# First attention pass: heads in pairs in the two row halves of TensorE, each pair of score products followed by its own masks

## The diff under test

The four groups are taken as two pairs: one group of a pair in rows 0 to 63, the other in rows 64 to 127, each with its own PSUM bank. A round has 22 steps. In each, TensorE issues the score products of both halves alternately, then both masks, then the transposed products of both halves, then their masks. The next scores wait for both maxima of the step before, the next transposed products for both exponentials. The transposed units lag 15 of 22 steps. The operands go to three slots of four heads for each half, used in rotation. The pipeline over the sequences has five stages in place of three, and the steps of the other work are redistributed; the output projections go two blocks to a bank, and the denominators have a buffer of their own (`l_t`).

```diff
-KS_ROWS = P - 1
-M_ROW = P - 1
+HALF = P // 2
+KS_ROWS = HALF - 1
...
-STEPS = HG * UNITS
-LAG = UNITS + 6
-PROBS_AT = [sum(4 * (S - k * P) for k in range(kb)) for kb in range(NT + 1)]
-PROBS = PROBS_AT[NT]
+PAIRS = HG // 2
+STEPS = PAIRS * UNITS
+LAG = UNITS + 4
+PROBS = 2 * 4 * S + 2 * 4 * 3 * P
+SLOTS = 3
...
-    q_st, k_st = sb("q_st", [P, H, S], F32R), sb("k_st", [P, H, S], F32R)
-    v_aug = sb("v_aug", [P, 2, NT, H, 2 * DK])
+    q_st, k_st = sb("q_st", [P, 4 * SLOTS, S], F32R), sb("k_st", [P, 4 * SLOTS, S], F32R)
+    v_aug = sb("v_aug", [P, 3, NT, H, 2 * DK])
...
+    QK, V, E_T, W_OUT, X_T = (2, 4, 6, 8), (3, 5, 7, 9), (10, 11, 13, 14), (18, 19), (20, 21)
+    MAX_ROWS = (UNITS + 1, 1)
+    STATS, COMBINE, NORM = (10, 13), 14, (17, 18)
+    DIVIDE_LATE, DIVIDE_EARLY = (13, 17, 20, 21), (2, 4, 8, 10)
+    SPLIT, KEEP = (2, 12), (6, 16)
...
+    def slot(b, pair):
+        return 4 * ((PAIRS * b + pair) % SLOTS)
...
-            def restack(b, g):
-
-                rows, heads = slice(4 * DK * (g % 2), 4 * DK * (g % 2 + 1)), slice(4 * g, 4 * g + 4)
+            def restack(b, pair):
+
+                first = slot(b, pair)
                 for r in range(PRODUCTS):
-                    for st, parts, blk in ((q_st, Q_PARTS, g // 2), (k_st, K_PARTS, ND + g // 2)):
-                        sp.dma_start(st[r:P:8, heads, :].bitcast(F32),
-                                     (e_hi, e_lo)[parts[r]][rows, blk, :].bitcast(F32)).then_inc(stacked[g].sem, 16)
+                    for st, parts, blk in ((q_st, Q_PARTS, pair), (k_st, K_PARTS, ND + pair)):
+                        sp.dma_start(st[r:P:4, first:first + 4, :].bitcast(F32),
+                                     (e_hi, e_lo)[parts[r]][:, blk, :].bitcast(F32)).then_inc(stacked[pair].sem, 16)
...
+                        pair, (width, h, heads) = s // UNITS, UNIT[s % UNITS]
+                        for u in range(2):
+                            dve.wait_ge(score_done.sem, score_done.at(b, 2 * s + u + 1))
+                            first = 8 * pair + 4 * u + h
+                            dve.tensor_reduce(neg_max[:, width - 1, first:first + heads],
+                                              ps[:, S_BANK + u, 0:heads * width * P]
+                                              .rearrange("p (h n) -> p h n", h=heads), AX.X, ALU.max,
+                                              negate=True).then_inc(max_done.sem, 1)
...
+                        pair, (width, h, heads) = n // UNITS, UNIT[n % UNITS]
+                        kb = NT - width
+                        read = {0: NT * (pair - 1) + (1, 3, 3, 4)[h], 1: NT * (pair - 1) + 2}
+                        act.wait_ge(pv_done.sem, pv_done.at(bb, read[kb] if kb in read else NT * pair + 1))
+                        for u in range(2):
+                            act.wait_ge(score_t_done.sem, score_t_done.at(bb, 2 * n + u + 1))
+                            first = probs_at(kb, h, u)
+                            act.activation(probs[:, first:first + heads * width * P],
+                                           ps[:, ST_BANK + u, 0:heads * width * P], ACT.Exp, scale=SCALE) \
+                                .then_inc(exp_done.sem, 1)
...
             def unit_scores(b, s):
 
-                g, (width, h, heads) = s // UNITS, UNIT[s % UNITS]
+                pair, (width, h, heads) = s // UNITS, UNIT[s % UNITS]
                 if s % UNITS == 0:
-                    pe.wait_ge(stacked[g].sem, stacked[g].at(b, RESTACKS))
-                pe.wait_ge(max_done.sem, max_done.at(b, s - 1))
+                    pe.wait_ge(stacked[pair].sem, stacked[pair].at(b, RESTACKS))
+                pe.wait_ge(max_done.sem, max_done.at(b, 2 * s))
                 n, qb = width * P, width - 1
-                dst = ps[:, S_BANK + s % 2, 0:heads * n]
                 for k in range(heads):
-                    pe.matmul(dst[:, k * n:(k + 1) * n], q_st[0:KS_ROWS, 4 * g + h + k, qb * P:n],
-                              k_st[0:KS_ROWS, 4 * g + h + k, 0:n], start=k == 0, stop=False)
-                masked(dst, width, heads, qb * P, 0).then_inc(score_done.sem, 1)
+                    for u in range(2):
+                        rows, at = slice(HALF * u, HALF * u + KS_ROWS), slot(b, pair) + h + k
+                        pe.matmul(ps[:, S_BANK + u, k * n:(k + 1) * n], q_st[rows, at, qb * P:n],
+                                  k_st[rows, at, 0:n], start=k == 0, stop=False)
 
             def unit_scores_t(b, n):
 
-                g, (width, h, heads) = n // UNITS, UNIT[n % UNITS]
+                pair, (width, h, heads) = n // UNITS, UNIT[n % UNITS]
                 if n % UNITS == 0:
-                    pe.wait_ge(max_in[g].sem, max_in[g].at(b, 16))
-                pe.wait_ge(exp_done.sem, exp_done.at(b, n - 1))
+                    pe.wait_ge(max_in[pair].sem, max_in[pair].at(b, 32))
+                pe.wait_ge(exp_done.sem, exp_done.at(b, 2 * n))
                 cols, kb = width * P, NT - width
-                dst = ps[:, ST_BANK + n % 2, 0:heads * cols]
                 for k in range(heads):
-                    pe.matmul(dst[:, k * cols:(k + 1) * cols],
-                              k_st[0:M_ROW + 1, 4 * g + h + k, kb * P:(kb + 1) * P],
-                              q_st[0:M_ROW + 1, 4 * g + h + k, kb * P:S], start=k == 0, stop=False)
-                masked(dst, width, heads, 0, 1).then_inc(score_t_done.sem, 1)
-
-            def weighted_values(b, par, g, kb):
-                pe.wait_ge(exp_done.sem, exp_done.at(b, UNITS * g + LAST_UNIT[kb] + 1))
+                    for u in range(2):
+                        rows, at = slice(HALF * u, HALF * (u + 1)), slot(b, pair) + h + k
+                        pe.matmul(ps[:, ST_BANK + u, k * cols:(k + 1) * cols], k_st[rows, at, kb * P:(kb + 1) * P],
+                                  q_st[rows, at, kb * P:S], start=k == 0, stop=False)
+
+            def masks(s, n):
+                if s is not None:
+                    width, h, heads = UNIT[s % UNITS]
+                    for u in range(2):
+                        masked(ps[:, S_BANK + u, 0:heads * width * P], heads, width, (width - 1) * P, 0) \
+                            .then_inc(score_done.sem, 1)
+                if n is not None:
+                    width, h, heads = UNIT[n % UNITS]
+                    for u in range(2):
+                        masked(ps[:, ST_BANK + u, 0:heads * width * P], heads, width, 0, 1) \
+                            .then_inc(score_t_done.sem, 1)
...
+            def a_round(b, ahead, inputs, scores, output, final):
+                if b >= 3:
+                    pe.wait_ge(proj_done.sem, proj_done.at(b - 3, 2))
+                for s in range(STEPS):
+                    unit = transposed_unit(b, s, scores, output)
+                    if scores:
+                        unit_scores(b, s)
+                        masks(s, None)
+                    if unit:
+                        unit_scores_t(*unit)
+                        masks(None, unit[1])
```

More of the change, by code:

```diff
@@ L182, in pass_one @@
     res_loaded = signal("res_loaded", 32)
[L183 to L184 removed]
+    stacked = [signal(f"stacked{g}", RESTACKS) for g in range(PAIRS)]
+    max_in = [signal(f"max_in{g}", 32) for g in range(PAIRS)]
     o_moved = [signal(f"o_moved{t}", 128) for t in range(ND)]
@@ L213, in second_unit, with values_at, probs_at @@
         return (b - 1, s - LAG + STEPS) if output else None
[L215 to L221, removed]
+    def values_at(b, s, scores, output):
+        for bb, live, t in ((b, scores, s), (b - 1, output, s + STEPS)):
+            for pair in range(PAIRS):
+                for kb in range(NT):
+                    if live and t == LAG + UNITS * pair + VALUES[kb]:
+                        yield bb, pair, kb
+    def slot(b, pair):
+        return 4 * ((PAIRS * b + pair) % SLOTS)
+    def probs_at(kb, h, u):
+        if kb == 0:
+            return (2 * h + u) * S
+        if kb == 1:
+            return 8 * S + (2 * h + u) * 3 * P
+        if kb == 2:
+            return 2 * S + (h // 2 * 2 + u) * S + h % 2 * 2 * P
+        return 6 * S + u * S + h * P
     with nc.Block() as block:
@@ new lines, in final_step @@
+            def final_step(b, s):
+                if s in DIVIDE_EARLY:
+                    divide(b, 1, DIVIDE_EARLY.index(s))
+                for k in range(2):
+                    if s == W_OUT[k] + 1:
+                        if k == 0:
+                            dve.wait_ge(res_loaded.sem, res_loaded.at(b, 32))
+                            if b >= 1:
+                                dve.wait_ge(x1_done.sem, x1_done.at(b - 1, 2))
+                        dve.wait_ge(wo_done.sem, wo_done.at(b, k + 1))
+                        dve.tensor_tensor(proj[:, 2 * k:2 * k + 2, :],
+                                          ps[:, A_BANK + k, :].rearrange("p (j d) -> p j d", j=2),
+                                          gate_bc[:, :].unsqueeze(1).broadcast_to([P, 2, D]), ALU.mult) \
```

(167 more changed lines are left out.)

299 lines of the change are left out of this document (100 added, 199 removed).

## The program it belongs to

```python
# x: 16 sequences of 512 tokens, 256 features; 16 heads of 16; sa..gb from silu(c) @ wmod, one row per sequence
h = _layernorm(x) * (1 + ca) + sa
Q, K, V = (proj(W) for W in (W_Q, W_K, W_V))        # rotary embedding on Q and K
scores = einsum('bhsd,bhtd->bhst', Q, K) / sqrt(16)
scores = where(causal, scores, -inf)
x = x + ga * (einsum('bhst,bhtd->bhsd', softmax(scores), V) @ W_O.T)
h = _layernorm(x) * (1 + cb) + sb
# second pass: per token, attention among the 16 heads, then a gated sum of 8 experts
x = x + gb * _L0_ffn_ref(h, ...)
```

## Baseline

| what | value |
|---|---|
| median of 3 runs | 2390.73 us (2388.15 to 2391.42) |
| the profiled execution | 2391.25 us, its span 2389.4 us |
| mean granted TensorE clock | 0.905 |
| TensorE busy | 2032.9 us (85%) |
| VectorE busy | 1553.3 us (65%) |
| ScalarE busy | 1107.2 us (46%) |
| GpSimd busy | 729.0 us (31%) |

### Profiler output for the unedited kernel

The page is one execution under the profiler, slowest core; times in us unless marked ns, Lnnn a source line. Parts: engine busy times, 40 slices in busy tenths (PEclk is TensorE's granted clock), DMA queues, the critical chain, the costliest instruction groups (busy, mean ns, idle before and its releaser), DMA issues.

```text
span 2389.4 us, 38552 instructions
## 1 busy us (share of the span) xinstructions
PE 2032.9 (85%) x14332; PEld 1399.2 (59%) x14332; DVE 1553.3 (65%) x3206; ACT 1107.2 (46%) x2162; POOL 729.0 (31%) x764
## 2 busy tenths in 40 slices
PE   3799999999999999998038789899888989998886
PEld 2566656666566665665025566666666666666654
DVE  4567777776776777765445666667666676676542
ACT  0344454454554445445034555545555455565432
POOL 2112222222222222211110243434444443343345
PEclk8799999999999999999555798989989898898988
DMA  2233333333333333332333444554334345543221
GB/s 59 63 92 100 93 95 91 89 82 80 95 83 97 101 97 94 88 89 55 77 96 94 103 104 105 122 122 115 90 88 112 99 110 122 122 120 84 57 57 38
DMA packets 206026, 219.84 MB, mean 92 GB/s; under 512 B 38968, under 2 KB 145848, under 8 KB 205840
## 3 DMA queue, kind: packets, MB, share of 16 engines
q1 hardware_dynamic: 196880, 208.47, 34.8%
q10 hardware_dynamic: 8960, 8.91, 1.3%
HBM read 56.25 MB, written 25.26 MB: 34 GB/s over the span
## 4 chain that ended last, share of the span: by engine, by line
PE 32%; DVE 9%; ACT 4%; issue 3%; POOL 1%; DMA 1%; SPq 0%; POOLq 0%; ACTq 0%; DVEq 0%
PE ps L1447 12%; PE ps L91 10%; PE ps L1349 3%; PE ps L1335 3%; DVE shared L1001 3%; PE ps L1319 2%; ACT hn L1115 2%; DVE neg_max L1050 2%; PE ps L1299 1%; PE ps L1414 1%; DVE shared L1073 1%; DVE acc L1042 1%; DVE xf L963 1%; ACT scaled L1206 1%; ACT probs L1166 1%
## 5 line engine op out<-in xcount | busy, mean ns | idle before, releaser
L346 DVE TENSOR_REDUCE neg_max<-ps 128x1 f32<-128x512 f32 (+3 forms) x704 | 441.2, 632 | 296.5 <-PE ps L479 292.0
L418 ACT ACTIVATE probs<-ps 128x512 f32<-128x512 f32 (+1 forms) x704 | 387.5, 559 | 498.9 <-PE ps L479 483.7
L479 PE MATMUL ps<-mask_b,ident_b 128*128 128x128 bf16 (+2 forms) x1408 | 362.4, 257 | 0.0
L504 PE MATMUL ps<-q_st,k_st 128*128 128x512 f32 (+3 forms) x1024 | 342.1, 386 | 3.4 <-DMA q_st<-neg_max_t 2.4
L491 PE MATMUL ps<-k_st,q_st 127*128 127x512 f32 (+3 forms) x1024 | 331.9, 376 | 15.2 <-DMA k_st<-e_hi 8.1
L491 PEld LDWEIGHTS ps<-k_st,q_st 127*128 127x128 f32 x1024 | 178.1, 197 | 116.3 <-DVE neg_max L346 72.7
L1447 PE MATMUL ps<-we_hi,h_hi 128*128 128x512 f32 x512 | 238.8, 466 | 6.7 <-DVE acc L1042 5.7
L1248 POOL TENSOR_TENSOR res<-res,scaled 128x256 f32<-128x256 f32 x192 | 143.2, 746 | 309.3 <-ACT scaled L1206 300.1
L1166 ACT ACTIVATE probs<-ps 128x512 f32<-128x512 f32 x256 | 138.9, 594 | 198.5 <-PE ps L1335 197.6
L479 PEld LDWEIGHTS ps<-mask_b,ident_b 128*128 128x128 bf16 x1408 | 137.3, 98 | 156.2 <-issue 87.7
L1447 PE MATMUL ps<-we_lo,h_hi 128*128 128x512 f32 x512 | 215.8, 421 | 0.0
(11 more groups left out here) (193 smaller groups left out, 4145.2 us busy)
## 6 DMA issues: line engine op xcount, KB each, us to landing
q_st<-e_hi SPq DMA_DIRECT2D x128, 128.0 KB, 2.6
k_st<-e_hi SPq DMA_DIRECT2D x128, 128.0 KB, 2.7
q_stage<-q_hi SPq DMA_DIRECT2D x64, 256.0 KB, 3.9
k_stage<-t_hi SPq DMA_DIRECT2D x64, 256.0 KB, 6.2
shared<-shared SPq DMA_DIRECT2D x128, 128.0 KB, 3.7
x_in<-in_L_attn_x_dram ACTq DMA_DIRECT2D x16, 512.0 KB, 3.9
k_st<-e_lo SPq DMA_DIRECT2D x64, 128.0 KB, 2.8
q_st<-e_lo SPq DMA_DIRECT2D x64, 128.0 KB, 2.8
```

The costliest lines, as they stand in the source:

```text
L346: dve.tensor_reduce(neg_max[:, width - 1, 4 * g + h:4 * g + h + heads], ps[:, S_BANK + s % 2, 0:heads * width * P] .rearrange("p (h n) -> ...
L418: act.activation(probs[:, first:first + heads * width * P], ps[:, ST_BANK + n % 2, 0:heads * width * P], ACT.Exp, scale=SCALE) \
L479: return pe.matmul(dst.rearrange("p (h n) -> p h n", h=heads)[:, :, first:first + P], ident_b[:, :], mask_b[:, which:which + 1, :].broadca ...
L504: pe.matmul(dst[:, k * cols:(k + 1) * cols], k_st[0:M_ROW + 1, 4 * g + h + k, kb * P:(kb + 1) * P], q_st[0:M_ROW + 1, 4 * g + h + k, kb * ...
```

## Measured

The edit saved 0.7% of the run time.

The changed kernel takes 2372.97 us (median of 18 runs, 2362.68 to 2384.43) where the kernel before takes 2388.86 us on the same chips (18 runs, 2382.8 to 2398.32): 0.993 of the time, 95% interval 0.9913 to 0.9947. The forecast was 2240 us. The profiled execution of the changed kernel has a span of 2364.1 us, 25.3 us less than the one before.

What follows compares the result with a forecast made beforehand. TensorE was taken to set the first pass's pace, VectorE close behind; a 55 us period saves 168 us over 16 sequences, filling and draining return about 20, a few us go to the clock: 2240 us, range 2190 to 2310.

Steps and rivals of the forecast that it cites:

- 49.5: TensorE's time per sequence in the first pass, forecast in us, to fall there from 61.5.
- The 3.5 us for turns from product to mask: First pass, TensorE: turns once per pair, 44 times fewer at roughly 0.08 us each, saving 3.5 us per sequence.
- the 8.5 us of the halves: First pass: score products of two heads in separate row halves drop half of 17 us of columns per sequence.
- 56 ns for each half-height product: Second pass reading: each further half-height product takes 56 ns against 123 ns at full height, so halves cost half.
- The round of 55 us: First-pass period per sequence: about 49.5 us of TensorE plus waiting for VectorE's reductions; 10.5 us times 16 saves 168 us.
- The clock: New TensorE idle time may lower the granted clock, as in the second pass (0.87); a few us allowed.
- Filling and draining: Another pipeline stage and a longer drain (15 of 22 steps, not 17 of 44) give back about 20 us.

## Looking back

### Why the prediction was wrong

The direction was right and the size was not: 16 us faster (2388.86 to 2372.97 us) for 150 forecast, and outside the range of 2190 to 2310 us. The main cause is that TensorE turns between half-height score products and full-height mask products 44 times in each round, and that the turns take back nearly all that the halves save: at full clock and with waits left out, TensorE's work in a round fell from 61.9 to 56.9 us and not to 49.5. The same kernel with its products at full height took 2352.31 us, 21 us less.

This table is worked out from the traces over ten steady rounds (the fourth to the thirteenth), in us per round. Work is the sum of the distances from the start of each product to the start of the next, less the waits, at full clock; the lower clock is what is left of the round. The work is good to about half a us, and to a whole one where the masks are of half height.

| kernel | TensorE's work | waits | lower clock | round |
|---|---|---|---|---|
| forecast | 49.5 | 5.5 | 0 | 55 |
| before | 61.9 | 3.8 | 0.6 | 66.2 |
| changed | 56.9 | 3.8 | 2.1 | 62.7 |
| changed, products at full height | 58.3 | 3.6 | 0.0 | 61.8 |
| changed, four masks together | 51.1 | 8.3 | 1.9 | 61.3 |
| changed, masks at half height | 47 | 7.7 | 6 | 61.4 |
| changed, short reductions | 56.6 | 2.2 | 0.6 | 59.4 |
| changed, half-height masks and short reductions | 48.1 | 4.1 | 2.2 | 54.4 |

**What was right.** The halves were forecast to run side by side, worth 8.5 us of TensorE per round. They do run side by side: in a pair the time to the mask grows by 0.05 us from 384 to 512 columns, the time of one stream, where it grows by 0.11 us at full height. The Trainium skill (TensorE: Matmul & The Clock Gate, Part 3, packing small matmuls) says that products in different row groups run at the same time, and these rows agree. The 3.5 us for turns from product to mask that come once per pair were about right too, as long as heights do not change: score products and masks together took 34.7 us per round before and 31.7 us in the new order at full height.

**The step that failed: the 8.5 us of the halves, booked without the turns between heights.** The forecast counted the turn from product to mask only as a gain. But the products are now of half height and the masks still of full height, so a new and dearer turn takes the old one's place, in both directions. For 384 columns a unit before took 0.28 us to its mask and 0.04 us after it, 0.64 us for two; the pair now takes 0.38 and 0.25 us, 0.63 us together. With the masks brought to half height too, types unchanged, the same pair took 0.29 and 0.03 us. Of the 8.5 us per round the halves brought 1.4 (56.9 us of work for 58.3 with the same order at full height); the other 7, about 110 us in 16 rounds, went into the turns. Bringing the masks to half height took about 9 us of work out of a round, of which up to 3.4 us are the masks' own 16,384 columns, now side by side (an estimate from 0.053 us for 128 columns), so by that reading too the turns hold 6 us or more. The Trainium skill (TensorEngine Tiling (Array Packing), Key Properties) says that a change of tiling mode, and not just of tile, drains TensorE; the trace agrees with that rule, with 0.09 us more before the mask and 0.22 us more after it than where the mask is of half height (0.05 us of the latter for the masks side by side). The traces show the distances, not what the engine does in them.

The trace before had a sign of this. The forecast read 56 ns for each half-height product out of the second pass's run of eight, where nothing of another height comes in between. The row behind that run, which starts at 1611.48 us, is

```profile
1612.08 0.50 PE L1447 MATMUL ps<-we_hi,h_hi 128*128 128x512 f32 x1
```

so the next full-height product starts 0.60 us after the first of the eight, and the last pair started 0.39 us in: 0.21 us for leaving the halves, where a pair inside the run follows the one before after 0.11 us. That distance belonged in the sum.

**The round of 55 us: a second step that failed.** The forecast had TensorE wait in light steps for both reductions of 0.63 us, some 5.5 us per round on top of 49.5 of work, and put nothing per round for the clock. In the changed kernel the waits were smaller than that, 3.8 us per round, 3.4 of them for maxima (the kernel before waited as long, nearly all for other things). But with the masks at half height TensorE's work was at or below the forecast's 49.5 us, and the kernel still took 2343.94 us, 29 us less than the changed one and outside the range: TensorE then waited 7.7 us per round, and the lower clock cost about 6. So the turns alone do not explain the miss; behind them stand the waits for maxima and the clock. With the reductions cut to a quarter of the columns and the turns kept, the kernel took 2312.15 us, 61 us less. Both edits gave 138 us, 2234.71 us, more than the two alone. How much of the 133 us each part holds depends on what else is taken out, and no single run gives it.

**The clock: allowed for, by another cause and too small.** A few us in all were set aside for a clock lowered by idle time. Between 200 and 1000 us the granted clock fell from 0.99 to 0.96 with TensorE as busy as before (754.85 and 752.87 us). With the same pairs at full height, and the same waits, it was 1.00; with four masks together, and twice the waits, it stayed at 0.96; with masks at half height as well it was 0.90. So it went with the half-height work and not with the waits; what in that work lowers it is not shown. At the lower of the two levels, 1.2 GHz, TensorE spent 58 of these 800 us, for 17 before and none with full-height products. There a product of the output projection takes 0.21 us from start to start where it takes 0.12 us at 2.4 GHz. By the table the lower clock costs 2.1 us per round, 1.5 more than before, about 24 us in 16 rounds. It is also more than the 1.4 us that the halves still earned, and so the full-height order has the shorter round.

**Filling and draining: 33 us for the 20 forecast.** The first round's scores begin 6 us later, and the stretch from the last round's start to the end of the first pass grew by 27 us, at a granted clock of 0.76 for 0.89 in that stretch before. Against 59 us won in the rounds between, that took more than half.

### What to carry to other kernels

Price a packed product together with what stands next to it. If a full-height product follows every pair, the turns can eat the whole saving, as here; running several packed products between turns, or packing the neighbours as well, is what can bring it back. It did so only in part: with fewer turns (2348.29 us) or none at the masks (2343.94 us) the kernel was about as fast as with no packing at all in the same order (2352.31 us), and the intervals of the three overlap, because VectorE's maxima came next. When a saving is taken from an engine that another one follows closely, cut both in one experiment before believing either number: here 29 and 61 us alone were 138 us together. Full height with short reductions was not run, so how much of the 138 us needs the packing is open.

### What the runs showed that was not expected

- Half-height work went with a lower granted clock of TensorE at equal busy time and equal waits: 0.96 for 1.00 in the steady rounds, 0.90 when the masks were of half height too. Over whole executions the changed kernel was granted 0.875 to 0.886 in 18 runs, full height in the same order 0.902 to 0.908 in 4.
- The spread of the changed kernel's times goes with this clock: the run with 0.875 took 2384.43 us and that with 0.886 took 2362.68 us, about 2 us for each 0.001.
- What the change gained came from the new order and not from the halves: with the products at full height and all else kept the kernel took 2352.31 us, for 2391.5 us of the kernel before on the same chip. Of that, the products with V, gathered for eight heads instead of four, fell from 10.9 to 9.7 us per round (start to start, waits left out, full clock). No run isolated this gain, nor the part of the new order of the input steps.
